# Image rows dealt to the partition blocks in turn, in a multi-scale convolution on one core

### What does this kernel compute?

```python
xc = conv2d(transpose(_gn(x), (0, 3, 1, 2)), conv1_w, conv1_b)       # 768 -> 16 channels
h = mean(xc, axis=(2, 3)) @ H_w.T + H_b
g = softmax(where(top2_mask(h), h, -inf), axis=1)                    # two of four experts
for i in range(4):
    f = 2 ** i
    up = resize(xc, (..., 64 * f, 64 * f), 'bilinear')
    Es[i] = resize(conv2d(up, convl_w, convl_b), xc.shape, 'bilinear')
out = conv2d(sum(Es * g), conv2_w, conv2_b)                          # 16 -> 768 channels
return x + transpose(out, (0, 2, 3, 1))
```

### What does the change do?

Before, a partition block held eight neighbouring rows of an image, and the blocks' free index ran over the rows inside it; a tap one row up or down shifted that index, and the block's first and last row came from the neighbouring block by other matrices. This made seven matrices (`UP`, `HERE`, `DOWN`, `FROM_ABOVE`, `FROM_BELOW`, `TOP`, `BOTTOM`), each with five column taps: 35 products of 128x128 weights for an image, 4992 columns.

After, row h lies in block h mod 8 with free index h div 8. A tap one row up or down is then a neighbouring block, and one block-tridiagonal matrix does all three row taps: five products over all 512 columns or nearly (1536 columns). What wraps from the last block to the first, and the image's border, is done by 20 products with weights of 32 columns, ten into the first 32 and ten into the last 32 output partitions. The loads, the stores, the projection's operand and the copy `es4` follow the new order. GpSimd builds the whole tridiagonal matrix of an image (three products with masks, two sums) ahead of its first matmul, in one of two buffers, and the corner weights in four small operations after the convolution of the image before.

```diff
-    slots_of = "b (q p j bb) w c -> b p j (bb w) q c"
+    slots_of = "b (n q p s bb) w c -> b p n s (bb w) q c"
...
+CORNERS = [(WRAP, NH - 1, FIRST, slice(1, NB), slice(0, NB - 1), LEFT, 0),
+           (WRAP, 0, LAST, slice(0, NB - 1), slice(1, NB), RIGHT, 1),
+           (RIM, 0, FIRST, slice(0, 1), slice(0, 1), LEFT_EDGE, 0),
+           (RIM, NH - 1, LAST, slice(NB - 1, NB), slice(NB - 1, NB), RIGHT_EDGE, 1)]
+CONV_PARTS = [(None, (MID,)), (None, (LEFT,)), (None, (RIGHT,)), (None, (LEFT_EDGE,)),
+              (WRAP, (MID,)), (WRAP, (LEFT, RIGHT)), (None, ())]
+CORNER_TAIL = [(WRAP, LEFT_EDGE), (WRAP, RIGHT_EDGE), (RIM, MID), (RIM, LEFT), (RIM, RIGHT), (RIM, LEFT_EDGE),
+               (RIM, RIGHT_EDGE)]
...
             for bi, b in enumerate(B_ORDER):
                 pool.wait_ge(gates_ready, b // 4 + 1)
...
                 weigh_taps(b, bi)
-                for part, m in enumerate(MAT_ORDER):
...
-                    nc.gpsimd.tensor_tensor(band[:, n % BANDS, :, blocks],
-                                            taps[:, MAT_ROW_TAP[m]].unsqueeze(2).broadcast_to(full),
-                                            masks[:, MAT_MASK[m], blocks].unsqueeze(1).broadcast_to(full),
-                                            ALU.mult).then_inc(band_ready, 1)
+                if bi >= 2:
+                    pool.wait_ge(band_used, bi - 1)
+                full = [P, NT, NH, R]
+                whole, term = band[:, bi % 2], band[:, BANDS - 1]
+                for kind in (SAME, ABOVE, BELOW):
+                    row = taps[:, MASK_ROW_TAP[kind]].unsqueeze(2).broadcast_to(full)
+                    mask = masks[:, kind].unsqueeze(1).unsqueeze(3).broadcast_to(full)
+                    link(nc.gpsimd.tensor_tensor(whole if kind == SAME else term, row, mask, ALU.mult))
+                    if kind == ABOVE:
+                        link(nc.gpsimd.tensor_tensor(whole, whole, term, ALU.add))
+                    if kind == BELOW:
+                        nc.gpsimd.tensor_tensor(whole, whole, term, ALU.add).then_inc(band_ready, 1)
+                if bi:
+                    pool.wait_ge(band_used, bi)
+                for kind, place, _, _, _, tap, block in CORNERS:
+                    last = nc.gpsimd.tensor_scalar(corner[:, kind, :, 2 * block], taps[:, tap],
+                                                   masks[:, SAME, place:place + 1], None, ALU.mult)
+                last.then_inc(band_ready, 1)
...
                         img_ps[32 * q:32 * q + 32, 2 * P * (c % 2):2 * P * (c % 2 + 1)],
-                        w1[:, AI[a] % 2, k, R * (1 - c // 2):R * (3 - c // 2)], xT[:, at % XT, q, :], start=(n == 0), stop=(n == STEPS - 1))
+                        w1[:, AI[a] % 2, k, R * (1 - c // 2):R * (3 - c // 2)], xT[:, at % XT, :, WW * q:WW * q + WW],
+                        start=(n == 0), stop=(n == STEPS - 1))
...
             def conv(b, part):
-                m = MAT_ORDER[part]
-                n = BI[b] * NM + part
+                n = BI[b]
+                image = xc_v[:, XC_PLACE[b]]
+                kind, column_taps = CONV_PARTS[part]
...
-                for ax in (MID, LEFT, RIGHT, LEFT_EDGE, RIGHT_EDGE):
-                    blk_out, blk_in = blk_ranges(m)
+                def corners(kind, ax):
+                    for of_kind, _, rows_out, k_out, k_in, _, block in CORNERS:
...
+                        nc.tensor.matmul(conv_v[rows_out, k_out, col_out],
+                                         corner[:, kind, ax, block:block + 2].rearrange("p h r -> p (h r)"),
+                                         image[:, k_in, col_in], start=False, stop=False)
+                def whole(ax):
                     col_out, col_in = column_ranges(ax)
-                    last = nc.tensor.matmul(
-                        conv_v[:, blk_out, col_out], band[:, n % BANDS, ax].rearrange("p h r -> p (h r)"),
-                        xc_v[:, XC_PLACE[b], blk_in, col_in],
-                        start=(part == 0 and ax == MID), stop=(part == NM - 1 and ax == RIGHT_EDGE))
-                last.then_inc(band_used, 1)
+                    return nc.tensor.matmul(conv_v[:, :, col_out], band[:, n % 2, ax].rearrange("p h r -> p (h r)"),
+                                            image[:, :, col_in], start=(part == 0), stop=(part == NC - 1))
...
-                nc.scalar.copy(es4[0:64, 2 * half:2 * half + 2, :],
-                               halves_ps[0:64, TURN["X", b, part] % RING]).then_inc(es4_ready, 1)
+                nc.scalar.copy(es4[0:64, half].rearrange("p k (t w) -> p t k w", t=2),
+                               halves_ps[0:64, TURN["X", b, part] % RING].rearrange("p t (k w) -> p t k w", w=WW)
+                               ).then_inc(es4_ready, 1)
```

More of the change, by code:

```diff
@@ L203 @@
 NT = 5
-UP, HERE, DOWN, FROM_ABOVE, FROM_BELOW, TOP, BOTTOM = range(7)
-MAT_ROW_TAP = [LEFT, MID, RIGHT, LEFT, RIGHT, LEFT_EDGE, RIGHT_EDGE]
 SAME, ABOVE, BELOW = range(3)
-MAT_MASK = [SAME, SAME, SAME, ABOVE, BELOW, SAME, SAME]
-MAT_ORDER = [HERE, FROM_ABOVE, UP, FROM_BELOW, DOWN, TOP, BOTTOM]
-NM = len(MAT_ORDER)
+MASK_ROW_TAP = [MID, LEFT, RIGHT]
+WRAP, RIM = range(2)
+FIRST, LAST = slice(0, 32), slice(P - 32, P)
+CORNERS = [(WRAP, NH - 1, FIRST, slice(1, NB), slice(0, NB - 1), LEFT, 0),
[6 more added lines that the diff above has]
+               (RIM, RIGHT_EDGE)]
+NC = len(CONV_PARTS)
 def resize_taps():
@@ L244, in column_ranges @@
             RIGHT_EDGE: (slice(WW - 1, WW), slice(WW - 1, WW))}[ax]
[L247 to L252, removed]
 def step_chunk(n):
@@ L331, in program @@
 def program(nc, x, conv1_w, conv1_b, convl_w, convl_b, conv2_w, conv2_b, H_w, H_b, out):
-    slots_of = "b (q p j bb) w c -> b p j (bb w) q c"
-    x_v = x.rearrange(slots_of, q=QN, p=2, j=4, bb=2)
-    out_v = out.rearrange(slots_of, q=QN, p=2, j=4, bb=2)
+    slots_of = "b (n q p s bb) w c -> b p n s (bb w) q c"
+    x_v = x.rearrange(slots_of, n=2, q=QN, p=2, s=2, bb=2)
+    out_v = out.rearrange(slots_of, n=2, q=QN, p=2, s=2, bb=2)
     coef = resize_taps()
@@ L351, in program @@
         w1T = sb("w1T", [P, KB, R])
-        stats = sb("stats", [P, CHUNKS + 1, G, 6])
+        stats = sb("stats", [P, CHUNKS + (SINGLE > 0), G, 6])
         ident = sb("ident", [P, P])
@@ L359, in program @@
         taps = sb("taps", [P, NT, NT, R])
-        masks = sb("masks", [P, 3, NH, R])
+        masks = sb("masks", [P, 3, NH])
         gates = sb("gates", [P, B, E])
@@ L393, in program @@
         es_lo = sb("es_lo", [P, PIX], F32R)
-        es4 = sb("es4", [P, QN, PIX], F32R)
+        es4 = sb("es4", [P, 2, NB, 2 * WW], F32R)
         band = sb("band", [P, BANDS, NT, NH, R])
+        corner = sb("corner", [P, 2, NT, 3, R])
         ring_ps = ctx.enter_context(nc.psum_tensor("ring_ps", [P, RING, QN, 2 * P], F32))
@@ L520, in load @@
                 if kind == "L":
-                    sp.dma_start(x_sb[:, n[0]], x_v[s, i[0] // 4, i[0] % 4]).then_inc(loaded[n], 16)
+                    sp.dma_start(x_sb[:, n[0]], x_v[s, i[0] // 4, i[0] // 2 % 2, i[0] % 2]).then_inc(loaded[n], 16)
                 else:
                     half = slice(2 * i[1], 2 * i[1] + 2)
-                    sp.dma_start(x_sb[:, n[0], 2 * n[1]:2 * n[1] + 2], x_v[s, i[0] // 4, i[0] % 4][:, half]
+                    sp.dma_start(x_sb[:, n[0], 2 * n[1]:2 * n[1] + 2], x_v[s, i[0] // 4, i[0] // 2 % 2, i[0] % 2][:, half]
                                  ).then_inc(loaded[n], 16)
@@ L560, in _ @@
             nc.gpsimd.memset(b2_raw[:, :], 0.0).then_inc(bias_zero, 1)
[L562 to L565, removed]
+            link(nc.gpsimd.memset(masks[:, :, :], 1.0))
+            for kind, first, stop, shift in ((SAME, 0, NH, 0), (ABOVE, 0, 1, -2), (ABOVE, 1, 2, 5), (ABOVE, 2, NH, -2),
+                                             (BELOW, 0, 6, 2), (BELOW, 6, 7, -5), (BELOW, 7, NH, 2)):
+                keep_where(masks[:, kind, first:stop], -R * (first + shift), [[-R, stop - first]], 1)
+                keep_where(masks[:, kind, first:stop], R * (first + shift) + R - 1, [[R, stop - first]], -1)
+            link(nc.gpsimd.memset(corner[:, :, :, :, :], 0.0))
             for part in range(2):
-                ins = nc.gpsimd.tensor_tensor(row_kind[:, part:part + 1], masks[:, SAME, part, 0:1],
-                                              masks[:, SAME, 2 + part, 0:1], ALU.add)
+                ins = nc.gpsimd.tensor_tensor(row_kind[:, part:part + 1], masks[:, SAME, part:part + 1],
+                                              masks[:, SAME, 2 + part:3 + part], ALU.add)
             ins.then_inc(masks_ready, 1)
@@ L610, in _ @@
             pool.wait_ge(w2_ready, 1)
-            nc.gpsimd.memset(es4[64:P, :, :].bitcast(F32), 1.0).then_inc(es4_ones, 1)
+            nc.gpsimd.memset(es4[64:P, :, :, :].bitcast(F32), 1.0).then_inc(es4_ones, 1)
             pool.wait_ge(es4_ones, 1)
@@ L617, in weigh_taps @@
                 all_e = taps[:, :, :, :].rearrange(flat)
```

(76 more changed lines are left out.)

### What does the profiler show before the change?

One profiled execution on the slowest core, in us unless ns is written; L12 is line 12 of the kernel. 1 busy time (PEld: TensorE's weight loads), 2 busy tenths in 40 slices (PEclk: granted clock), 3 DMA queues, 4 the chain that ended last, 5 costly groups with the idle time before them and its releaser, 6 DMA issues.

```text
span 1451.0 us, 24055 instructions
## 1 busy us (share of the span) xinstructions
PE 1189.7 (82%) x8700; PEld 814.9 (56%) x8700; DVE 1029.3 (71%) x2747; ACT 661.9 (46%) x1549; POOL 313.9 (22%) x381
## 2 busy tenths in 40 slices
PE   0679999988987999789968899887787899779863
PEld 0466676656654777466546666555555665445531
DVE  6869988678469897764797884569766755636654
ACT  3578999553423797545225784411551352100110
POOL 1083003403041000340540001065004104344100
PEclk9989999999986999799978999978898898667865
DMA  9798897499999999999999998999999999999999
GB/s 344 256 359 318 301 370 288 176 392 319 399 366 416 409 389 349 378 395 387 392 412 411 390 377 288 388 396 402 416 390 344 399 411 414 417 416 410 401 416 388
DMA packets 188162, 540.01 MB, mean 372 GB/s; under 512 B 12810, under 2 KB 12810, under 8 KB 188044
## 3 DMA queue, kind: packets, MB, share of 16 engines
q1 hardware_dynamic: 118140, 336.75, 61.4%
q10 hardware_dynamic: 69904, 201.74, 34.9%
HBM read 337.12 MB, written 201.33 MB: 371 GB/s over the span
## 4 chain that ended last, share of the span: by engine, by line
PE 45%; DMA 23%; DVE 16%; ACT 5%; issue 5%; SPq 4%; POOL 1%; ACTq 0%; DVEq 0%; POOLq 0%
PE ring_ps L680 16%; DMA x_sb<-in_x 12%; DMA out<-x_sb 10%; PE conv_ps L750 10%; DVE x_sb L1010 9%; PE img_ps L697 8%; PE ring_ps L781 8%; DVE stats L926 7%; SPq L521 3%; ACT xT L803 2%; PE ring_ps L710 1%; SPq L494 1%; PE ring_ps L769 1%; ACT unread_squares L831 1%; ACT unread_copy L833 1%
## 5 line engine op out<-in xcount | busy, mean ns | idle before, releaser
L1010 DVE TENSOR_TENSOR x_sb<-x_sb,ring_ps 128x768 f32<-128x768 f32 x512 | 462.1, 950 | 299.5 <-PE ring_ps L781 215.8
L926 DVE BATCH_NORM_STATS2 stats<-x_sb 128x6 f32<-128x192 f32 x1792 | 473.0, 344 | 36.7 <-DMA x_sb<-in_x 26.8
L803 ACT COPY xT<-ring_ps 128x1024 f32<-128x1024 f32 x384 | 377.0, 1012 | 194.1 <-PE ring_ps L680 130.7
L781 PE MATMUL ring_ps<-w,es 128*128 128x512 f32 (+1 forms) x1024 | 335.8, 447 | 126.0 <-DVE x_sb L1010 107.7
L680 PE MATMUL ring_ps<-ident,x_sb 128*128 128x128 f32 x3072 | 402.4, 284 | 25.2 <-DVE x_sb L1010 10.4
L680 PEld LDWEIGHTS ring_ps<-ident,x_sb 128*128 128x128 f32 x3072 | 351.5, 146 | 101.9 <-issue 56.0
L781 PEld LDWEIGHTS ring_ps<-w,es 128*128 128x128 f32 x1024 | 190.9, 232 | 250.1 <-DVE x_sb L1010 169.2
L643 POOL TENSOR_TENSOR band<-taps,masks 128x640 f32<-128x640 f32 (+1 forms) x112 | 132.9, 1203 | 515.7 <-PE conv_ps L750 511.9
L697 PE MATMUL img_ps<-xT,w 128*32 128x256 f32 x3072 | 216.2, 389 | 16.2 <-ACT xT L803 15.2
L750 PE MATMUL conv_ps<-xc,band 128*128 128x1 f32 (+8 forms) x1120 | 221.4, 346 | 0.7 <-POOL band L643 0.7
L750 PEld LDWEIGHTS conv_ps<-xc,band 128*128 128x128 f32 x1120 | 159.0, 198 | 69.9 <-issue 67.3
(11 more groups left out here) (94 smaller groups left out, 361.1 us busy)
## 6 DMA issues: line engine op xcount, KB each, us to landing
x_sb<-in_x SPq DMA_DIRECT2D x128, 1536.0 KB, 11.3
out<-x_sb ACTq DMA_DIRECT2D x256, 768.0 KB, 9.8
x_sb<-in_x SPq DMA_DIRECT2D x172, 768.0 KB, 9.3
w_rep<-in_L_conv_conv_w ACTq DMA_DIRECT2D x1, 384.0 KB
wl_raw<-in_L_conv_convl_w SPq DMA_DIRECT2D x8, 9.0 KB
gate_w<-in_L_conv_H_w SPq DMA_DIRECT2D x8, 0.2 KB
w_raw<-in_L_conv_conv_w SPq DMA_DIRECT2D x1, 48.0 KB
b_raw<-in_L_conv_conv_b SPq DMA_DIRECT2D x2, 3.0 KB
```

Of the source, the lines that this page charges most:

```text
L781: last = nc.tensor.matmul(flat_ps[:, buf, part], es4[:, q, (i % 4) * P:(i % 4 + 1) * P], w2[:, part], start=True, stop=True)
L803: nc.scalar.copy(xT[:, at % XT], ring_ps[:, TURN["T", a, n] % RING]).then_inc(xT_copied, 1)
L926: ins = nc.vector.bn_stats(stats[:, c, g, :], group)
L1010: nc.vector.tensor_tensor(x_sb[:, n, 2 * half + q % 2, :], x_sb[:, n, 2 * half + q % 2, :], flat_ps[:, TURN["E", b, t] % RING, 0:D], ALU.a ...
```

### How fast was the old version?

| | before |
|---|---|
| time, median of 3 runs | 1455.33 us (1452.26 to 1455.84) |
| span of the profiled execution | 1451.0 us |
| TensorE matmul busy | 1189.7 us, 82% |
| VectorE busy | 1029.3 us, 71% |
| ScalarE busy | 661.9 us, 46% |
| GpSimd busy | 313.9 us, 22% |
| transfers | 540.01 MB, mean 372 GB/s |
| time in which the convolution's matmuls waited for GpSimd | 0.7 us, once |
| time in which the expansion's matmuls waited for VectorE's add | 107.7 us, 110 times |

### What happened to the run time?

The edit saved 0.65% of the run time.

The changed kernel took 1444.84 us (median of 7 runs, 1441.77 to 1448.29), the kernel before 1455.33 us beside it. The ratio is 0.9935, with an interval of 0.9918 to 0.9952: 0.65% faster, about 10 us, where 27 us were forecast. The profiled execution has a span of 1441.5 us.

The account below looks back on a forecast made before the run. TensorE's order of work and the transfers were taken to limit in turns from 255 us on. 57 us off the chain, less 12 us of added waits, left 45; 60% let through gave 27 us: 1428 us, range 1400 to 1451.

Parts of the forecast that it names:

- What bounds: From 255 us on, where the convolutions run, TensorE's order of work and the transfers were said to limit in turns.
- Columns: Convolution on TensorE: 4992 columns of an image become 3072, 1536 of them for corners, freeing 85 us over 16 images.
- The chain of waits: Convolution's products: about two thirds of them lie on the chain, so 57 us of it are freed.
- The late matrices: GpSimd ahead of an image's first matmul: some 5 us more work, charged 4 us in three places, 12 us.
- The share let through: From 255 us on: 60% of the 45 us left reach the end, 27 us, as most windows' transfer engines are busy.
- The other side, 1465 us: Transfers hold the end; later first matmuls and a lower clock cost more than the columns give; slower had chance 0.10.

### Why was the prediction wrong?

The main cause of the measured outcome: the change freed 102 us of TensorE, and some 10 us reached the end, because the transfers hold the kernel in most of the stretches where it convolves. Before, 181 of the 221 us of convolution lay in windows whose transfer engines had a busy share of 1.00 to 1.02. With half of the reloads and half of the stores left out of both kernels, the same change was worth 47 us (1363.74 to 1316.69 us) instead of 10. With all transfers, taking away another 92 us of the convolution's 119 us gained nothing (1449.19 against 1444.84 us).

- What bounds: the prediction said that TensorE's order of work and the transfers take turns. That is too weak for most stretches with convolutions: from 365 to 500 us the transfer engines showed a busy share of 1.01 and 397 GB/s before, and 396 GB/s after, with 13 us less of TensorE's work in that window.
- Columns: 85 us of TensorE were to be freed. The step held in kind and was sized low: the convolution went from 221.4 to 119.0 us, 102 us less. The whole matrices took 66.6 us, and the corners, which run side by side in strips, 52.4 us; each had been counted at the same 1536 columns of an image, some 68 us for all 16. That strips overlap was read from the projection's row, 3072 instructions of 389 ns in 216.2 us. That row does not show it alone, as full weights overlap in the same sense (1120 instructions of 346 ns in 221.4 us); the corners' 0.49 ns a column beside 0.89 do.
- The chain of waits (the work that ended last, followed back from the end): two thirds of the convolution lay on it, so 57 us of it were counted as gain. This failed. A second chain ran close behind: when the convolution shrank, its share fell from 10 to 3%, and that of loads and stores rose from 22 to 31%. Its share of the chain, some 145 us, was here no more than an upper bound on the gain.
- The late matrices: GpSimd now builds an image's whole matrix ahead of the first matmul, and 12 us were charged for that in three places. The wait is there, but with all transfers only 6.1 us of it show, and they cost nothing: with GpSimd's five operations cut to one the time was 1445.31 us. With half of the reloads and stores left out the wait was 14.4 us in three places, close to the forecast. That the charge brought the forecast nearer to the measured time was luck.
- The share let through: of the 45 us left after that charge, 60% were to reach the end. This is the step that failed in size, and in reasoning too: 27 us forecast, 10 measured. The 60% came from no row. The prediction itself saw most windows busy without a gap and room only in windows like that from 255 to 365 us, where 27 of the 221 us of convolution lay. There the rate did rise, from 301 to 317 GB/s. In the busy windows it stayed as it was (365 to 500 us) or rose by 6 to 8 GB/s (as from 394 to 402 between 950 and 1100 us). When TensorE had put out the last set of gates, 14 us were gained. Four of them were lost again in the last 240 us, where the rate dipped from 416 to 366 GB/s between 1330 and 1366 us.
- The other side, 1465 us: the transfers hold the end, and the late matrices and a lower clock on an emptier TensorE cost more than the columns give. Its first half is what the runs show; the losses did not outweigh the gain. The clock did fall, from a mean of 0.879 to 0.844, and the matmuls other than the convolution took 21 us more. No run held the clock, so its part in the 10 us stays open. TensorE's idle time grew by 71.5 us besides, and with half of the reloads and stores left out the same change lengthened the other matmuls by only 6 us.

What stays open: taking bytes out brought back 37 of the 92 us that were lost. With half of the reloads and stores left out, 99 us were freed and 47 reached the end. The rest shows as longer waits of TensorE for VectorE's add (19 us more), for the whole matrices (14) and for the low half of the experts' sum (12), and as slower matmuls (6); no run took these away one by one. Nor did a run tell whether the transfers hold by their rate or by the round trip in which a slot is stored before its next load can start; both fall when bytes are left out.

### What carries over to other kernels?

Before pricing a faster stage, look at the transfer engines in the windows of that very stage. Here their busy share was at 1 and the rate mostly within a few per cent of the best slice, and 102 us less of the stage's engine time were worth 10, whatever its share of the chain of waits. A cheap test is to take bytes, not work, out of both versions: if the difference between them grows, as here from 10 to 29 and to 47 us, transfers were hiding some of it.

### What did the runs show of the hardware?

- The transfers of this one core level off at 414 to 417 GB/s in the best of the late slices (others lie lower), in the kernel before and in every changed version that moved all bytes, whether the convolution's matmuls took 221.4 us, 119.0 us or 26.9 us.
- With less work for TensorE its clock was lower each time: a mean granted clock of 0.879, then 0.844 with 102 us less convolution, then 0.806 with 92 us less again. The expansion's matmuls, the same instructions in all three, took a mean of 447, 470 and 487 ns.
- The corners in 32-column strips ran side by side: at a granted clock of 1.00 their columns took 0.49 ns each, and those of the 128-column matrices 0.89 ns.
